# Two transformer layers as one row of 64 turns, with norm and feed-forward between the turns and the mask added by the matrix engine

## The chip, the cores and the metric

The kernel runs on one core of one Trainium2 chip. Its engines are PE (matrix products; PEld are its weight loads), DVE and ACT (elementwise work, reductions, activations; both read PSUM), POOL (elementwise work out of SBUF alone here) and SP (issues DMAs). Each has its own stream of instructions, executed in order; semaphores tie the streams together, and the program sets them by hand. The metric is the time of one execution in device microseconds.

## The reference

x has 32 samples of 128 tokens with 128 features. Two mixtures of experts come first (8 gated ones and a shared one; then 8 of which each token takes two) and are added to x. Then comes what the change touches:

```python
z = einsum('bsd,bdh->bsh', x, W[cat_ids]) + b[cat_ids]   # a matrix for each sample
for l in range(2):                                        # two layers
    h = shift_token(z)              # features 64..127 come from the token before
    q, k, v = split(h @ wqkv)       # 8 heads of 64
    q, k = rotary(l2norm(q) * qs), rotary(l2norm(k) * ks)
    sim = 8 * q @ k.T;  mask: i < j or i > j + 64
    z = z + (softmax(sim) @ v) @ wo
    h = layernorm(shift_token(z)) * lg + lb
    a, g = split(h @ w1 + b1)       # 341 + 341 features
    z = z + (a * gelu(g)) @ w2 + b2
out = x + z
```

## The kernel before

`mixtures` does the two mixtures, `inner_layers` the rest, and only the latter (with the semaphores of its weight loads) is changed. All its matrix products are in float32. xT and zT hold the states with features on the partitions, 4096 tokens long; a tile is 512 tokens, four samples.

The stages follow one another. First the eight tiles of the mixtures' result are loaded (`load_y`, on ACT's DMA queue), added by DVE, transposed by PE, added to xT, multiplied with each sample's matrix (`condition`) and written to zT by ACT with its bias (L1459). Then, for each layer:

- `attention`: a software pipeline over 32 samples. `step(l, k, p)` on each engine is one turn and works on several samples at once, each in another stage: LAG_T turns after its projections (L1206, L1211) a sample's q and k are transposed (L1261), LAG_S turns after come its scores (L1221), then the exponentials (L1373), the transposes of P (L1243), the values (L1233) and the output projection (L1251). DVE rotates q and k out of PSUM (L1487), adds the mask while it copies the scores to SBUF (L1494), finds the maxima (L1506), sums the squares (L1510), clips them (L1513), normalises P by the sums that ACT's exponentials accumulate (L1518, L1520) and copies half of the transposed P (L1501). POOL adds the two parts of the rotation (L1172), takes the power -1/2 of the sums (L1175) and scales q and k (L1179). V goes to SBUF and by DMA to the weights' place (L1146); it is the stationary operand of the values, two heads side by side in the array. The order of the groups in a turn is written out by hand on each engine. Turns 0 to 5 and those after the last sample's projections only fill and empty the pipeline.
- `norm`: when all 32 samples are through, DVE shifts and centres tile after tile, PE makes mean and variance with a matrix of ones (L1271, L1276), ACT squares, takes the logarithm of all tiles (L1419) and then the exponential (L1422).
- `feed_forward`: tile after tile, three pairs of matmuls up (L1285), gelu on ACT (L1435), the product on DVE (L1564), three matmuls down (L1294); in the last layer POOL adds xT (L1195), PE transposes (L1302), ACT copies (L1426), SP stores.

Between the layers, and between these parts, an engine waits for the last tile or sample of the part before. All eight PSUM banks are in use in attention and in feed-forward.

Of the kernel before, what the change touches and what calls it, by code (L numbers as in the profile page):

```python
# [16 lines left out]
BF16 = mybir.dt.bfloat16  # L17
# [37 lines left out]
LAYER_LOADS = 16 * LAYERS * (3 + len(CH))  # L55


LAG_H, LAG_T, LAG_S, LAG_E, LAG_PT, LAG_PV, LAG_WO = -2, 1, 2, 3, 4, 5, 6
# [13 lines left out]
def build_program(nc, a):  # L72
    with ExitStack() as ctx:
# [13 lines left out]
        layers_loaded = ctx.enter_context(nc.semaphore("layers_loaded"))  # L87
# [12 lines left out]
def mixtures(nc, a, ctx, xT, zT, xh, cst, wbig, idx, ps, y_rows, y_scattered, sel_loaded, layers_loaded, small):  # L100
# [143 lines left out]
    def _(sp):  # L244
# [117 lines left out]
        for l in range(LAYERS):  # L362
            at = W_QKV + l * 3 * INNER
            sp.dma_start(wbig[:, at:at + 3 * INNER], a["L1_ffn_wqkv"][l]).then_inc(layers_loaded, 16)
            at = W_O + l * INNER
            sp.dma_start(wbig[:, at:at + INNER].rearrange("p (j d) -> p j d", d=D),
                         a["L1_ffn_wo"][l].rearrange("(j p) d -> p j d", p=P)).then_inc(layers_loaded, 16)
            at = W_1 + l * 2 * HID
            sp.dma_start(wbig[:, at:at + 2 * HID], a["L1_ffn_w1"][l]).then_inc(layers_loaded, 16)
            for c, cw in enumerate(CH):  # L370
                at = W_2 + (l * len(CH) + c) * D
                sp.dma_start(wbig[0:cw, at:at + D], a["L1_ffn_w2"][l, c * P:c * P + cw, :]).then_inc(layers_loaded, 16)
# [654 lines left out]

def inner_layers(nc, a, ctx, xT, zT, xh, cst, wbig, ps, y_rows, y_scattered, sel_loaded, layers_loaded, small):
# [10 lines left out]
    onehot_done, bias_ready, bias_done = sem("onehot_done"), sem("bias_ready"), sem("bias_done")  # L1039
    z_mm, z_done = sem("z_mm"), sem("z_done")  # L1040
    y_loaded = [sem(f"y_loaded{k}") for k in range(4)]
# [3 lines left out]
    rope_read, ss_done, radd, ss_sum = sem("rope_read"), sem("ss_done"), sem("radd"), sem("ss_sum")  # L1045
    rnorm = sem("rnorm")
    qkn_ready, tq_ready, tk_ready = sem("qkn_ready"), sem("tq_ready"), sem("tk_ready")
    qT_ready, kT_ready = sem("qT_ready"), sem("kT_ready")
    s_mm, mask_done, max_done, exp_done = sem("s_mm"), sem("mask_done"), sem("max_done"), sem("exp_done")
    recip_done, pn_done = sem("recip_done"), sem("pn_done")  # L1050
    pt_ready = [sem("pt_ready0"), sem("pt_ready1")]
    pt_copied = [sem("pt_copied0"), sem("pt_copied1")]
    v_copied, o_ready, o_copied = sem("v_copied"), sem("o_ready"), sem("o_copied")
    wo_ready, resid = sem("wo_ready"), sem("resid")
    vst_loaded = [sem("vst_loaded0"), sem("vst_loaded1")]

    h2_ready, mean_ready, hc_done, lsq_done = sem("h2_ready"), sem("mean_ready"), sem("hc_done"), sem("lsq_done")
    var_ready, lnv_done, rstd_done = sem("var_ready"), sem("lnv_done"), sem("rstd_done")
    hn_done, hl_done = sem("hn_done"), sem("hl_done")
    fa_ready, fg_ready, gelu_done, hm_done = sem("fa_ready"), sem("fg_ready"), sem("gelu_done"), sem("hm_done")  # L1060
    dn_done, z2_done = sem("dn_done"), sem("z2_done")
    fin_done, fin_t, fin_c = sem("fin_done"), sem("fin_t"), sem("fin_c")
    out_stored = sem("out_stored")
# [4 lines left out]
    ones_d, eps = sb("ones_d", [P, P]), sb("eps", [P, 1])  # L1068
    minus_half = sb("minus_half", [P, 2 * HEADS])

# [3 lines left out]
    ss, rr = sb("ss", [P, 2, 2 * HEADS]), sb("rr", [P, 2 * HEADS])  # L1074
    qT, kT = sb("qT", [P, INNER]), sb("kT", [P, INNER])
    v_all, vst = sb("v_all", [P, NB, INNER]), sb("vst", [P, 2, INNER])
    smp = sb("smp", [P, 2, 2, HEADS, S])
    sm, prob = smp[:, 0], smp[:, 1]
    nmax, rsum, rinv = sb("nmax", [P, 2, HEADS]), sb("rsum", [P, 2, HEADS]), sb("rinv", [P, 2, HEADS])
    pT, oT = sb("pT", [P, HEADS, S]), sb("oT", [P, INNER])  # L1080
    h2 = sb("h2", [P, 2, TILE])

    fin = h2[:, 0, :]
    y_tok = smp[:, :, :, :, :].rearrange("p a b h s -> p (a b h s)").rearrange("p (n k q d) -> p n k q d", n=4, k=2, d=D)
    sel = xh[:, :].bitcast(F32)
    MIX_T = (4, 5)

# [576 lines left out]
```

## Time and profile before

| | us |
|---|---|
| median of 3 runs | 1690.83 (1688.44 to 1692.02) |
| the profiled execution | 1688.04 |
| its span, first to last instruction | 1686.3 |
| mixtures, to about | 890 |
| loading, mixing and conditioning, to the first shift | 913.6 |
| attention, norm, feed-forward of the first layer | 914 to 1297 |
| the same of the second layer, and the result | 1297 to 1686.3 |

Over the span PE is busy 92%, DVE 75%, ACT 62%, POOL 56%. These are averages over stages with different limits, so the stages have to be looked at one by one. An instruction's duration is longer than its distance from the next one of its engine, since neighbours overlap a little; where an engine is full, the distances count.

### The profile page before, as it was taken

The numbers are of one execution on the slowest core, as the hardware profiler recorded it, in microseconds if no ns is written. First come the engines' busy times: TensorE is split into PE (matmuls) and PEld (weight loads), VectorE is DVE, ScalarE is ACT, GpSimd is POOL, SyncE is SP. The second block draws the span as 40 slices with busy tenths as digits, with TensorE's granted clock in tenths as the row PEclk, the third lists the DMA queues.
The fourth block names the chain that finished last, engine by engine and source line by source line (L and its number), as shares of the span: only waits on it lengthen the run. The fifth ranks groups of instructions, "written<-read, shape, count | busy, mean of one in ns | idle before, by whom it ended". The sixth has DMA issues, their size and how long they took to land. (4 is left out here: it accounts for less than half of the span.)

```text
span 1686.3 us, 27266 instructions
## 1 busy us (share of the span) xinstructions
PE 1549.0 (92%) x8216; PEld 1137.1 (67%) x8216; DVE 1270.7 (75%) x1937; ACT 1052.5 (62%) x2539; POOL 939.3 (56%) x565
## 2 busy tenths in 40 slices
PE   7999999999999993999975899999788799999788
PEld 6888888888888872777753577777433477777533
DVE  6777777777777774777754799999544799999643
ACT  4555555555555551666643799898542699998542
POOL 4353447435734555466652888888000888888101
PEclk9999999999999996999997899999999899999999
DMA  7435222222312212355544000100000000001001
GB/s 209 174 133 196 97 90 87 75 66 62 116 55 66 72 32 85 100 154 164 159 155 115 7 32 31 37 31 31 20 0 7 13 32 31 31 31 38 20 7 44
DMA packets 102607, 122.45 MB, mean 73 GB/s; under 512 B 13771, under 2 KB 75701, under 8 KB 101237
## 3 DMA queue, kind: packets, MB, share of 16 engines
q1 hardware_dynamic: 85764, 90.27, 16.3%
q0 software_dynamic: 8304, 26.88, 5.0%
q10 hardware_dynamic: 8448, 4.20, 0.9%
q8 instruction: 44, 0.72, 0.2%
q14 instruction: 47, 0.38, 0.1%
HBM read 69.08 MB, written 35.46 MB: 62 GB/s over the span
## 5 line engine op out<-in xcount | busy, mean ns | idle before, releaser
L487 PE MATMUL ps<-xl,whi 128*128 128x512 f32 x898 | 333.5, 401 | 1.7 <-DVE xl L986 1.7
L676 ACT ACTIVATE hh<-ps 128x512 fp32r<-128x512 f32 x288 | 172.3, 598 | 251.8 <-DVE ps L770 251.8
L775 DVE TENSOR_TENSOR hl<-ps,hh 128x512 fp32r<-128x512 f32 x288 | 199.2, 692 | 122.0 <-ACT hh L676 117.7
L1172 POOL TENSOR_TENSOR wbig<-wbig 128x1024 f32<-128x1024 f32 x64 | 151.3, 2364 | 162.7 <-DVE wbig L1487 154.8
L487 PE MATMUL ps<-xh,whi 128*128 128x512 f32 x576 | 233.1, 405 | 5.3 <-DVE xl L788 3.1
L487 PE MATMUL ps<-xh,wlo 128*128 128x512 f32 x576 | 227.5, 395 | 0.0
L770 DVE TENSOR_TENSOR ps<-s_buf,ps 128x512 f32<-128x512 f32 x288 | 199.7, 693 | 28.1 <-PE ps L487 23.5
L414 POOL TENSOR_TENSOR zT<-zT,m_buf 128x512 f32<-128x512 f32 x64 | 82.8, 1293 | 246.7 <-DVE m_buf L781 246.4
L1175 POOL TENSOR_TENSOR rr<-ss,minus_half 128x16 f32<-128x16 f32 x64 | 186.2, 2910 | 42.9 <-DVE ss L1513 42.5
L1373 ACT ACTIVATE smp<-smp,nmax 128x128 f32<-128x128 f32 x512 | 198.5, 390 | 2.0 <-DVE nmax L1506 0.6
L487 PEld LDWEIGHTS ps<-xl,whi 128*128 128x128 f32 x898 | 166.8, 190 | 34.3 <-issue 2.0
L670 ACT ACTIVATE s_buf<-ps 128x512 f32<-128x512 f32 x288 | 172.3, 598 | 22.3 <-PE ps L487 22.3
L487 PE MATMUL ps<-hh,whi 128*128 128x512 f32 x357 | 140.6, 394 | 1.3 <-DVE hl L775 1.3
L487 PE MATMUL ps<-hl,whi 128*128 128x512 f32 x357 | 140.5, 394 | 0.0
L487 PE MATMUL ps<-hh,wlo 128*128 128x512 f32 x357 | 139.5, 391 | 0.0
L1206 PE MATMUL ps<-wbig,hT 128*128 128x512 f32 x256 | 128.8, 627 | 9.3 <-DVE wbig L1487 5.6
L487 PEld LDWEIGHTS ps<-xh,whi 128*128 128x128 f32 x576 | 108.9, 189 | 32.1 <-DVE hl L775 5.2
L433 POOL DMA_INDIRECT y_rows<-m_buf,stage x92 | 89.7, 975 | 72.3 <-DVE m_buf L992 42.8
L487 PEld LDWEIGHTS ps<-xh,wlo 128*128 128x128 f32 x576 | 109.0, 189 | 26.1
L1179 POOL TENSOR_TENSOR qkn<-wbig,rr 128x1024 f32<-128x1024 f32 x64 | 121.8, 1903 | 8.5 <-POOL rr L1175 0.2
L385 POOL TENSOR_TENSOR wlo<-stage,whi 128x1536 fp32r<-128x1536 f32 x35 | 122.8, 3509 | 2.8
L1233 PE MATMUL ps<-pT,vst 128*64 128x128 f32 x1024 | 101.0, 279 | 5.2 <-ACT oT L1401 5.2
(183 smaller groups left out, 3247.9 us busy)
## 6 DMA issues: line engine op xcount, KB each, us to landing
slot_rows<-wbig SPq DMA_DIRECT2D x10, 1690.0 KB, 7.9
vst<-v_all SPq DMA_DIRECT2D x64, 256.0 KB, 2.3
wlo<-low_w POOLq DMA_DIRECT2D x23, 704.0 KB, 4.6
stage<-L_cond_Wg SPq DMA_DIRECT2D x32, 256.0 KB, 2.7
stage<-L_cond_Wu SPq DMA_DIRECT2D x32, 256.0 KB, 3.1
stage<-L_cond_Wd SPq DMA_DIRECT2D x32, 256.0 KB, 4.1
stage<-slot_rows SPq DMA_DIRECT2D x23, 260.0 KB, 4.2
low_w<-low SPq DMA_DIRECT2D x16, 256.0 KB, 4.4
```

The source lines that it names most:

```text
L385: pool.tensor_tensor(lo, src, hi.bitcast(F32), ALU.subtract).then_inc(w_ready, 1)
L487: mm = pe.matmul(out, lhs[0:rows, cols], rhs, start=start and k == 0, stop=stop and k == 2)
L670: act.activation(s_buf[:, c % 2, :], ps[:, G[c % 2], :], ACT.Silu).then_inc(s_ready, 1)
L676: act.activation(hh[:, c, :], ps[:, U[c % 2], :], ACT.Copy).then_inc(hi_ready, 1)
L770: dve.tensor_tensor(ps[:, U[c % 2], :], s_buf[:, c % 2, :], ps[:, U[c % 2], :], ALU.mult).then_inc(h_ready, 1)
L775: dve.tensor_tensor(hl[:, c, :], ps[:, U[c % 2], :], hh[:, c, :].bitcast(F32), ALU.subtract).then_inc(lo_ready, 1)
L1172: pool.tensor_tensor(rot[:, :], t1[:, :], t2[:, :], ALU.add).then_inc(radd, 1)
L1175: pool.tensor_tensor(rr[:, :], ss[:, t.par], minus_half[:, :], ALU.pow).then_inc(rnorm, 1)
L1179: pool.tensor_tensor(qkn[:, :].rearrange("s (h d) -> s h d", d=DH), rot[:, :].rearrange("s (h d) -> s h d", d=DH), rr[:, :].unsqueeze(2).t ...
L1206: mm = pe.matmul(ps[:, QK + n, :], hT[:, t.par, :], wbig[:, w:w + INNER], start=True, stop=True)
L1233: mm = pe.matmul(ps[DH * (h % 2):DH * (h % 2) + DH, VO, (h // 2) * S:(h // 2 + 1) * S], vst[:, t.par, h * DH:(h + 1) * DH], pT[:, n, :], s ...
L1373: e = act.activation(prob[:, t.par, n, :], sm[:, t.par, n, :], ACT.Exp, bias=nmax[:, t.par, n:n + 1], accum_out=rsum[:, t.par, n:n + 1])
```

## The change

The two layers become one row of 64 turns (`TURNS` = 77 with those that run out), written out without loops. Sample n of layer l is turn 32 l + n; the norm and feed-forward of a tile of four samples are cut into pieces, each in its own turn from 9 turns after the tile's first sample on (`tile_in(t, phase)`, phases 0 to 8), in slots of PE's, ACT's and DVE's turn. The second layer's first samples start while the first layer's last tiles are still in the feed-forward. Mixing and conditioning of tiles 2 to 7 go into the first turns too; SP issues half of the loads of y.

In a turn: PE writes the mask (bf16) into the score banks as a first product with the identity and the scores accumulate on it; maxima and exponentials read PSUM. P is not normalised. V stays in SBUF with a column of ones beside each head, and the values are made with P stationary and V streaming, so that the output comes with tokens on the partitions and with its sums; DVE divides (`normalise_o`), PE transposes the output (`transpose_o`). The copies of q and k, and of P, are one instruction each. POOL clips the sums. The variance is made by columns (`variance`), its power by POOL, and PE spreads it over the partitions (`spread`). The bias of the norm goes into b1 (`first_bias`). Bank 7 (F) and bank 1 (F2, the second one of q and k) serve norm, feed-forward and conditioning.

```diff
-LAG_H, LAG_T, LAG_S, LAG_E, LAG_PT, LAG_PV, LAG_WO = -2, 1, 2, 3, 4, 5, 6
...
+LAG_H, LAG_T, LAG_S, LAG_E, LAG_PT, LAG_PV, LAG_WO = -2, 1, 2, 3, 4, 4, 5
...
+    def in_turn(t, lag):
+
+        n = t - lag
+        return n if 0 <= n < NS else None
+
+    def tile_in(t, phase):
+
+        k = t - T_MEAN - phase
+        return k // 4 if k % 4 == 0 and 0 <= k // 4 < NG else None
...
+        for k in range(ZR):
+            sp.wait_ge(y_scattered[k], 16 * BPT * len(range(k, NTILES, ZR)))
+        for g in range(NT):
+            sp.dma_start(y_tok[:, g, 0], y_rows[g * TILE:(g + 1) * TILE, :].rearrange("(q p) d -> p q d", p=P))\
+                .then_inc(y_loaded[g], 16)
...
+        def shifted(t, g):
...
+            pool.tensor_copy(h2[0:64, :], z[0:64, :]).then_inc(h2_ready, 1)
+            pool.wait_ge(h2_ready, 2 * g + 1)
+            pool.tensor_copy(h2[64:P, :].rearrange("p (b s) -> p b s", s=S)[:, :, 1:S],
+                             z[64:P, :].rearrange("p (b s) -> p b s", s=S)[:, :, 0:S - 1]).then_inc(h2_ready, 1)
...
+        def normalise(n):
+            pool.wait_ge(rope_read, n + 1)
+            at_least(pool, qkn_ready, n)
+            pool.tensor_tensor(rot[:, :], t1[:, :], t2[:, :], ALU.add).then_inc(radd, 1)
...
+            pool.tensor_tensor(rr[:, :], ssm[:, :], minus_half[:, :], ALU.pow).then_inc(rnorm, 1)
...
+            pool.tensor_tensor(qkn[:, :].rearrange("s (h d) -> s h d", d=DH),
+                               rot[:, :].rearrange("s (h d) -> s h d", d=DH),
+                               rr[:, :].unsqueeze(2).to_broadcast([P, 2 * HEADS, DH]), ALU.mult)\
+                .then_inc(qkn_ready, 1)
...
+        def scores(n):
+            pe.wait_ge(t_copied, n + 1)
+            at_least(pe, exp_done, n)
+            for half in range(2):
+                pe.matmul(ps[:, SC + half, :], ident_h[:, :], mask_h[:, :, :].rearrange("i n j -> i (n j)"), start=True,
+                          stop=False)
+            for k in range(HALVES):
...
+                    rows = slice(DH * half, DH * half + DH)
+                    mm = pe.matmul(ps[:, SC + half, k * S:(k + 1) * S], qT[rows, k * S:(k + 1) * S],
+                                   kT[rows, k * S:(k + 1) * S], start=False, stop=(k == HALVES - 1))
+            mm.then_inc(s_mm, 1)
...
+        def transpose_o(t, n):
...
+            at_least(pe, resid, n)
+            for j in range(HALVES):
+                mm = pe.transpose(ps[:, VO, j * S:(j + 1) * S], on[:, j * P:(j + 1) * P], ident)
+            mm.then_inc(ot_ready, 1)
...
+        def values(n):
+            pe.wait_ge(pt_copied, n + 1)
+            for k in range(HEADS):
+                at = k % HALVES * (DH + 1)
+                mm = pe.matmul(ps[:, X + k // HALVES, at:at + DH + 1], pT[:, k, :], vst[:, n % RING, head(k), :],
+                               start=True, stop=True)
+            mm.then_inc(o_ready, 1)
...
+        def variance(g):
+            pe.wait_ge(lsq_done, g + 1)
+            at_least(pe, hm_done, 3 * g)
+            for j in range(BPT):
+                mm = pe.matmul(ps[:, F, j:j + 1], lsq[:, j * S:(j + 1) * S], ones_d[:, 0:1], start=True, stop=True)
+            mm.then_inc(var_ready, 1)
+
+        def spread(g):
+            pe.wait_ge(rstd_done, g + 1)
+            for j in range(BPT):
+                mm = pe.matmul(ps[:, F, j * S:(j + 1) * S], rstd[:, j:j + 1].to_broadcast([P, P]), ident, start=True,
+                               stop=True)
+            mm.then_inc(rstd_ready, 1)
...
+        def gate(g, c):
+            w = W_1 + g // NT * 2 * HID + HID + c * P
...
+                pe.wait_ge(hl_done, g + 1)
+            if c == 1:
+                pe.wait_ge(gelu_done, 3 * g + 1)
+            pe.matmul(ps[0:CH[c], F2 if c == 2 else F, :], wbig[:, w:w + CH[c]], hln[:, :], start=True, stop=True)\
+                .then_inc(fg_ready, 1)
...
+        def up(g, c):
+            w = W_1 + g // NT * 2 * HID + c * P
+            if c == 0:
+                pe.wait_ge(gelu_done, 3 * g + 2)
+                at_least(pe, fin_c, last_layer(g))
+            if c == 2 and g + 1 < NG:
+                pe.wait_ge(hc_done, g + 2)
+            if c == 2:
+                pe.wait_ge(hm_done, 3 * g + 1)
+            pe.matmul(ps[0:CH[c], F2 if c == 1 else F, :], wbig[:, w:w + CH[c]], hln[:, :], start=True, stop=True)\
+                .then_inc(fa_ready, 1)
...
+        def down(g):
+            pe.wait_ge(hm_done, 3 * g + 3)
+            for c, cw in enumerate(CH):
+                w = W_2 + (g // NT * len(CH) + c) * D
+                mm = pe.matmul(ps[:, F2, :], wbig[0:cw, w:w + D], hm[0:cw, c, :], start=(c == 0), stop=(c == len(CH) - 1))
+            mm.then_inc(dn_done, 1)
...
+        def slot_one(t):
+            for phase, do in ((4, lambda g: up(g, 0)), (5, lambda g: up(g, 2)), (2, spread), (3, lambda g: gate(g, 1))):
+                g = tile_in(t, phase)
+                if g is not None:
+                    do(g)
...
+        def slot_two(t):
+            user = [g for g in (tile_in(t, 4), tile_in(t, 6), tile_in(t, 3)) if g is not None]
+            if user or t < NT - 1:
+                if t < NS:
+                    pe.wait_ge(rope_read, t + 1)
+                else:
+                    second_bank_read(t)
+            for phase, do in ((4, lambda g: up(g, 1)), (6, down), (3, lambda g: gate(g, 2))):
+                g = tile_in(t, phase)
+                if g is not None:
+                    do(g)
+            if t < NT - 1:
+                condition(t + 1, F2)
+
+        def slot_three(t):
+            for phase, do in ((0, mean), (1, variance), (2, lambda g: gate(g, 0))):
+                g = tile_in(t, phase)
+                if g is not None:
+                    if g == 0 and phase == 0:
+                        pe.wait_ge(b1_done, 1)
+                    do(g)
...
+        transpose_mix(0, 5)
+        transpose_mix(1, 6)
+        condition(0, 3)
+        pe.wait_ge(mask_set, HALVES + 1)
+        pe.wait_ge(layers_loaded[0], LOADS[0])
...
+        for t in range(TURNS):
+            n = in_turn(t, 0)
+            if n is not None:
+                projections(t, n)
+            n = in_turn(t, LAG_S)
+            if n is not None:
+                scores(n)
+            n = in_turn(t, LAG_T)
+            if n is not None:
+                transpose_qk(t, n)
+            slot_one(t)
+            n = in_turn(t, LAG_WO)
+            if n is not None:
+                transpose_o(t, n)
+            n = in_turn(t, LAG_PT)
+            if n is not None:
+                transpose_p(t, n)
+            slot_two(t)
+            n = in_turn(t, LAG_WO)
+            if n is not None:
+                out_proj(n)
+            n = in_turn(t, LAG_PV)
+            if n is not None:
+                values(n)
+            slot_three(t)
 
...
+        def exps(n, heads):
...
+            if heads[0] == 0:
+                act.wait_ge(max_done, n + 1)
+                at_least(act, pt_ready, n - 1)
+            for k in heads:
+                e = act.activation(prob[:, n % 2, k, :], ps[:, SC + k // HALVES, k % HALVES * S:(k % HALVES + 1) * S], ACT.Exp, bias=nmax[:, n % 2, k:k + 1])
...
+        for g in range(NT):
+            act.dma_start(y_tok[:, g, 1], y_rows[T + g * TILE:T + (g + 1) * TILE, :].rearrange("(q p) d -> p q d", p=P))\
+                .then_inc(y_loaded[g], 16)
...
+            g = tile_in(t, 3)
+            if g is not None:
+                if g == 0:
+                    act.wait_ge(b1_done, 1)
+            exps(in_turn(t, LAG_S + 1), (4, 5, 6, 7))
+            if g is not None:
+                gelu(g, 0)
+            n = in_turn(t, 0)
+            if n is not None:
+                squares(n)
+                copy_v(n)
+            n = in_turn(t, LAG_T)
+            if n is not None:
+                copy_qk(n)
+            if g is not None:
+                gelu(g, 1)
+            n = in_turn(t, LAG_WO)
+            if n is not None:
+                copy_o(n)
+            m = tile_in(t, 1)
+            if m is not None:
+                square_rows(m)
+            n = in_turn(t, LAG_H)
+            if n is not None:
+                shift(n)
+            if g is not None:
+                gelu(g, 2)
+            exps(in_turn(t, LAG_S), (0, 1, 2, 3))
+            if t < NT - 1:
+                condition(t + 1, F2)
...
-                at_least(dve, exp_done, t.n - 1)
-                dve.tensor_tensor(sm[:, t.par], ps[:, SC:SC + 2, :].rearrange("i h (n j) -> i (h n) j", j=S),
-                                  cst[:, C_MASK:C_MASK + S].unsqueeze(1).to_broadcast([P, HEADS, S]), ALU.add)\
-                    .then_inc(mask_done, 1)
...
-                dve.wait_ge(mask_done, t.n + 1)
-                dve.tensor_reduce(nmax[:, t.par], sm[:, t.par], AX.X, ALU.max, negate=True).then_inc(max_done, 1)
...
-                dve.wait_ge(exp_done, t.n + 1)
-                at_least(dve, pn_done, t.n - 1)
-                dve.reciprocal(rinv[:, t.par], rsum[:, t.par]).then_inc(recip_done, 1)
-                dve.wait_ge(recip_done, t.n + 1)
-                dve.tensor_tensor(prob[:, t.par], prob[:, t.par],
-                                  rinv[:, t.par].unsqueeze(2).to_broadcast([P, HEADS, S]), ALU.mult).then_inc(pn_done, 1)
...
+        def normalise_o(n):
+            dve.wait_ge(o_ready, n + 1)
+            at_least(dve, ot_ready, n)
+            o = ps[:, X:X + 2, 0:HALVES * (DH + 1)].rearrange("i a (n e) -> i a n e", e=DH + 1)
+            rv = rinv[:, :].rearrange("i (a n) -> i a n", a=2)
+            dve.reciprocal(rv, o[:, :, :, DH]).then_inc(recip_done, 1)
+            dve.wait_ge(recip_done, n + 1)
+            dve.tensor_tensor(on[:, :].rearrange("i (n a d) -> i a n d", a=2, d=DH), o[:, :, :, 0:DH],
+                              rv.unsqueeze(3).to_broadcast([P, 2, HALVES, DH]), ALU.mult).then_inc(o_normed, 1)
+
+        def residual(n):
...
+        def maxima(n):
...
+            dve.tensor_reduce(nmax[:, n % 2], ps[:, SC:SC + 2, :].rearrange("i h (n j) -> i (h n) j", j=S), AX.X, ALU.max,
+                              negate=True).then_inc(max_done, 1)
...
+        def copy_p(n):
...
+            dve.tensor_copy(pT[:, :, :].rearrange("j n i -> j (n i)"), ps[:, X:X + 2, :].rearrange("s n d -> s (n d)"))\
+                .then_inc(pt_copied, 1)
...
+        for t in range(TURNS):
+            n = in_turn(t, LAG_PV + 1)
+            if n is not None:
+                normalise_o(n)
+            n = in_turn(t, LAG_WO + 1)
+            if n is not None:
+                residual(n)
...
+            n = in_turn(t, 0)
+            if n is not None:
+                rotate(n)
+                sum_squares(n)
+            g = tile_in(t, 2)
+            if g is not None:
+                scaled(g)
+            n = in_turn(t, LAG_PT)
+            if n is not None:
+                copy_p(n)
...
+            g = tile_in(t, 4)
+            if g is not None:
+                product(g, 0)
+                product(g, 1)
+            g = tile_in(t, 5)
+            if g is not None:
+                product(g, 2)
+            n = in_turn(t, LAG_S)
+            if n is not None:
+                maxima(n)
+            g = tile_in(t, 6)
+            if g is not None:
+                add_down(g)
```

## Rows read from the trace of the kernel before

**Rows 1.** Busy time by stage; columns: stretch, length, busy (count) per engine, PEclk, DMA.
```profile
914.00:972.00 58.00, 43.27 (x233) 26.38 (x234) 43.57 (x52) 37.27 (x110) 43.74 (x19) 0.85 0.04 14
972.00:1180.00 208.00, 207.23 (x1595) 152.65 (x1594) 206.20 (x282) 187.73 (x614) 183.75 (x77) 1.00 0.09 33
1180.00:1203.00 23.00, 17.38 (x161) 15.24 (x159) 11.68 (x18) 12.83 (x47) 2.17 (x2) 1.00 0.10 36
1203.00:1229.00 26.00, 16.18 (x32) 5.26 (x32) 13.80 (x28) 14.29 (x22) 0.00 (x0) 0.95 0.00 0
1229.00:1297.00 68.00, 65.18 (x144) 26.35 (x144) 31.05 (x46) 20.55 (x32) 0.00 (x0) 0.97 0.00 0
1297.00:1347.00 50.00, 34.74 (x174) 20.61 (x175) 36.19 (x43) 30.34 (x87) 37.17 (x16) 0.86 0.03 11
```

**Rows 2.** Timeline of PE's weight loads, one turn: start, us, engine, instruction, count, idle before.
```profile
1064.41 0.97 PEld L1221 LDWEIGHTS ps<-kT,qT 64*128 64x128 f32 x16 [0.76 <-issue]
1065.50 1.34 PEld L1233 LDWEIGHTS ps<-pT,vst 128*64 128x64 f32 x16
1067.01 0.86 PEld L1243 LDWEIGHTS ps<-cst,smp 128*128 128x128 f32 x8 [0.17 <-issue]
1067.84 0.97 PEld L1251 LDWEIGHTS ps<-oT,wbig 128*128 128x128 f32 x8
1068.73 0.91 PEld L1261 LDWEIGHTS ps<-cst,qkn 128*128 128x128 f32 x8
1069.60 0.30 PEld L1206 LDWEIGHTS ps<-wbig,hT 128*128 128x128 f32 x2
...
1072.38 0.75 PEld L1221 LDWEIGHTS ps<-kT,qT 64*128 64x128 f32 x12 [0.76 <-issue]
```

**Rows 3.** The same timeline in the feed-forward, the same load of two tiles.
```profile
1238.92 0.19 PEld L1285 LDWEIGHTS ps<-v_all,wbig 128*128 128x128 f32 x1 [0.24 <-issue]
...
1246.65 0.19 PEld L1285 LDWEIGHTS ps<-v_all,wbig 128*128 128x128 f32 x1 [0.24 <-issue]
```

**Rows 4.** Timeline of PE in the mixtures, two matmuls in a row.
```profile
620.67 0.39 PE L487 MATMUL ps<-xl,whi 128*128 128x512 f32 x1
620.90 0.40 PE L487 MATMUL ps<-xh,wlo 128*128 128x512 f32 x1
```

**Rows 5.** The router's matmuls: count, ns least/median/most, first and last start.
```profile
L533 PE MATMUL ps<-gwT,zT x15: 170/256/256, 172.9 to 174.4; 128*128 128x8 f32 x15
```

**Rows 6.** Groups by line: out<-in, count | busy us, mean ns | idle before, releaser.
```profile
L1382 ACT ACTIVATE wbig<-ps 128x1024 f32<-128x1024 f32 x64 | 65.5, 1023 | 57.3 <-PE ps L1206 52.3 <-DVE ss L1510 5.0
L1487 DVE TENSOR_TENSOR wbig<-ps,tab_c 128x1024 f32<-128x1024 f32 x64 | 77.8, 1216 | 31.2 <-ACT wbig L1382 31.2
L1487 DVE TENSOR_TENSOR wbig<-ps,tab_s 128x512 f32<-128x512 f32 x128 | 81.7, 679 | 0.0
L1506 DVE TENSOR_REDUCE nmax<-smp 128x8 f32<-128x1024 f32 x64 | 77.4, 1210 | 0.1
L1435 ACT ACT_TABLE_LOAD x2 | 2.6, 1283 | 0.0
```

**Rows 7.** Timeline of ACT: conditioning, the first shift, and the last copy.
```profile
900.38 0.37 ACT L1459 ACTIVATE zT<-ps,biasT 128x128 f32<-128x128 f32 x1 [22.82 <-PE ps L1325]
...
905.29 1.14 ACT L1459 ACTIVATE zT<-ps,biasT 128x128 f32<-128x128 f32 x4 [0.19 <-PE ps L1325]
...
913.64 0.31 ACT L1359 ACTIVATE hT<-zT 64x128 f32<-64x128 f32 x1
...
1682.77 0.60 ACT L1426 ACTIVATE v_all<-ps 128x512 f32<-128x512 f32 x1 [1.80 <-PE ps L1302]
```

**Rows 8.** POOL's groups by line.
```profile
L1172 POOL TENSOR_TENSOR wbig<-wbig 128x1024 f32<-128x1024 f32 x64 | 151.3, 2364 | 162.7 <-DVE wbig L1487 154.8 <-POOL qkn L1179 0.5
L1175 POOL TENSOR_TENSOR rr<-ss,minus_half 128x16 f32<-128x16 f32 x64 | 186.2, 2910 | 42.9 <-DVE ss L1513 42.5
L1179 POOL TENSOR_TENSOR qkn<-wbig,rr 128x1024 f32<-128x1024 f32 x64 | 121.8, 1903 | 8.5 <-POOL rr L1175 0.2
```

More of the change, by code:

```diff
@@ L1046, in inner_layers @@
[L1046 to L1053, printed above, removed]
@@ L1189, in _ @@
         pool.wait_ge(const_done, 5)
-        for l in range(LAYERS):
-            attention(pool, l, step)
-        for g in range(NT):
-            pool.wait_ge(z2_done, (LAYERS - 1) * NT + g + 1)
-            at_least(pool, fin_t, g)
-            pool.tensor_tensor(fin[:, :], xT[:, tile(g)], zT[:, tile(g)], ALU.add).then_inc(fin_done, 1)
+        for t in range(TURNS):
+            g = tile_in(t, 0)
+            if g is not None:
+                shifted(t, g)
+            g = tile_in(t, 2)
+            if g is not None:
+                power(g)
+            g = tile_in(t, 3)
+            if g is not None and last_layer(g) >= 0:
+                sum_states(g)
+            n = in_turn(t, 0)
+            if n is not None:
+                normalise(n)
@@ new lines, in projections @@
+        def projections(t, n):
+            pe.wait_ge(hs_ready, 2 * n + 2)
+            at_least(pe, rope_read, n)
+            second_bank_read(t)
+            for k in range(2):
+                w = W_QKV + (3 * (n // NB) + k) * INNER
+                mm = pe.matmul(ps[:, QK + k, :], hT[:, n % 2, :], wbig[:, w:w + INNER], start=True, stop=True)
+            mm.then_inc(qk_ready, 1)
+            at_least(pe, resid, t - LAG_WO)
+            w = W_QKV + (3 * (n // NB) + 2) * INNER
+            pe.matmul(ps[:, VO, :], hT[:, n % 2, :], wbig[:, w:w + INNER], start=True, stop=True).then_inc(v_ready, 1)
@@ L1301, in result @@
             for j in range(BPT):
[L1302 removed]
+                mm = pe.transpose(ps[:, F, j * S:(j + 1) * S], fin[:, j * S:(j + 1) * S], ident)
             mm.then_inc(fin_t, 1)
[L1305 to L1318 removed]
@@ L1329, in _ @@
+        def slot_three(t):
[5 more added lines that the diff above has]
+                    do(g)
+            g = tile_in(t, 7)
+            if g is not None and last_layer(g) >= 0:
+                result(t, g)
         pe.wait_ge(onehot_done, 2)
-        pe.matmul(ps[:, 7, 0:NB], biases[:, :], onehot[:, :], start=True, stop=True).then_inc(bias_ready, 1)
+        pe.matmul(ps[:, F, 0:NB], biases[:, :], onehot[:, :], start=True, stop=True).then_inc(bias_ready, 1)
@@ L1343, in _ @@
-        pe.wait_ge(const_done, 5)
-        for l in range(LAYERS):
-            attention(pe, l, step)
-            norm(l)
-            feed_forward(pe, l, ffn)
-            down(l, NT - 1, 1)
-            down(l, NT - 1, 2)
-        result(NT - 2)
-        result(NT - 1)
+        transpose_mix(0, 5)
[3 more added lines that the diff above has]
+        pe.wait_ge(layers_loaded[0], LOADS[0])
+        pe.wait_ge(const_done, 5)
+        pe.wait_ge(bias_done, 1)
```

719 lines of the change are left out of this document (304 added, 415 removed).

## The prediction, made before the changed kernel was run

> **What bounds the kernel now.** I read the stages first, then one turn on PE, then the durations of the other engines' instructions.
>
> The change touches only what comes after the mixtures, from about 890 us on; what lies before is the same in both kernels. [rows 1] cut the first layer into stages. The attention loop (972 to 1180) has PE busy 207.23 of 208 and DVE 206.20: both are full. Around it little is full: the first six turns take 58 us with 43 of PE, the last turns 23 with 17, the norm 26 with 16; the feed-forward (68) is full on PE again. The second layer repeats this, its first six turns taking 50 us.
>
> A busy PE says little by itself, because its ends are modelled, so I read one turn in the order of its weight loads [rows 2]. From scores to scores it takes 7.97 us: scores 1.09, values 1.51, transposes of P 0.83, output projection 0.89, transposes of q and k 0.87, projections 2.78. Each group starts where the one before it ends, and no row names another engine as releaser. Turns of 7.97 alternate with turns of 8.30, in which DVE's copy of P is awaited. So 7.97 is PE's own floor, and DVE stands barely above it. In the feed-forward the same load returns after 7.73 us [rows 3]; a tile has nine 512-column matmuls of two passes each (each float32 matmul leaves two records), so a pass is 0.429 and a matmul 0.86. Any added PE work costs its full length; work taken from DVE gives back at most the 0.3 in every other turn.
>
> **The change, PE first, per turn.**
> - Mask: two bf16 matmuls of 512 columns. No row has that form. The one-pass 512-column matmul of the mixtures follows the next after 0.23 [rows 4], a float32 one takes 0.86 (two passes). I take 0.23, as bf16 matmuls (the router's) leave one record each in the trace and float32 ones two: 2 x 0.23 = 0.46. Ends 0.46 and 1.7; no row streams 512 columns faster.
> - Transposes of the normalised output, new: four, half of 0.87 [rows 2], so 0.44.
> - Values: 16 passes as before, but P is now the stationary operand (128 columns) and 65 columns stream. With 8 columns streaming, passes follow each other in 1.5/14 = 0.107 [rows 5], so the load sets it: 16 x 0.107 = 1.71 against 1.51, +0.20. Ends: -0.6 (0.055 each, were the load hidden) and +0.3 (0.11 each, as in the output projection).
> - All else of a turn stays. Base 7.97 + 0.46 + 0.44 + 0.20 = 9.07.
>
> A tile's norm and feed-forward fall into four kinds of turn, by phase modulo 4. Mean, six ups and gates and three downs: 0.86 each, 8.57 together. The variance becomes 8 passes of one column at 0.107 = 0.86 (before 0.86, no change); the spreading of the reciprocal deviation is new, 8 passes at 0.11 = 0.89. So:
> - kind 0: two ups, mean: 9.07 + 2.57 = 11.64
> - kind 1: up, variance: 9.07 + 1.72 = 10.79, and PE waits for DVE's copy of P, now 1024 columns (1.21) with only the output projection (0.89) to hide it: with handoffs +0.55 = 11.34
> - kind 2: spread, three downs, gate: 9.07 + 4.32 = 13.39
> - kind 3: two gates: 10.78
>
> Mean 11.79. PE is the bound in all four if the others keep pace, which I looked at by chain:
> - ACT and DVE: squares 1.02, rotation 1.22 + 2 x 0.68, sum of squares 1.21, copy of P 1.21, maxima 1.21 [rows 6], eight exponentials 2 x 1.14 by the bias activations of the same size out of PSUM [rows 7], then the next squares: 9.5, with the two products of kind 0 (0.7 each, as a 512-column DVE instruction) 10.9. Each is below its turn, by 0.7 at the least. Queued behind the maxima on DVE is only the add of the down product; behind ACT's wait for the maxima are the next turn's squares.
> - Tables: gelu now stands between exponentials in each of 16 tiles, so two loads per tile, 32 x 1.28 = 41 us [rows 6]. One falls ahead of the first gelu, while PE is still in kind 2's long slots, the other behind the last gelu, before the exponentials; in both places ACT would wait anyway. I take 0; with that cover gone 41.
> - POOL: 2.36 + 2.91 + 1.90 [rows 8], and the clip that comes from DVE, for which I allow 0.3: 7.5 per turn. In a turn of kind 0 it also makes the two shift copies of the norm, each half as long as the 2.36 addition, so 2.4 for both: 9.9 of 11.64; in kind 2 a power of 4 columns (16 take 2.91, so about 0.7). What it ends with is needed 4 us into the next turn: hidden.
> - Queues: SP loses 64 loads of the values and gets half of the y loads, ACT keeps the other half, all issued at once ahead of the first turn. The layers' weights are ahead of them on SP's queue, issued some 30 us earlier. I take 0.
>
> **Stages.** Start: before, the first shift waits for all eight tiles (913.6); now only for the first tile's four bias activations (900.4 and on [rows 7]), with one more tile of y ahead: the first projections at 902, 12 earlier. Turns 0 to 8 are a chain, not PE's sum: QK 1.71, squares 1.02, rotation 2.58, condition 0.9, its activations 1.14, three handoffs from PE of 0.2 each [rows 7] and the others together about 1, so 8.4, and 9.5 at the lower clock (the granted clock was 0.85 in the first six turns before [rows 1]); from turn 2 sums, maxima and four exponentials stand ahead of the activations: 11, then 11.6 with the copy of P. 2 x 9.5 + 2 x 11 + 3 x 11.6 + 11 (24 passes for the bias) + 9.8 = 97. Turns 9 to 12 lack ups and downs: 42. Turns 13 to 63: 13 x (11.64 + 11.34 + 13.39) + 12 x 10.78 + 2 for results = 604. Turns 64 to 76 run out: four turns with the last scores and two tiles' matmuls 33; then the last two tiles' chain from mean to result, some 20 steps, PE's 21 us of passes with 10 of others between: 31; from the last copy to the end 3.5 [rows 7]. Together 67.
>
> Sum: 902 + 97 + 42 + 604 + 67 = 1712 of span against 1686.3, so +26. The profiled execution lasted 1688.04 in all, 1.7 above its span; the median of the runs (1690.83) is 2.8 above that. Forecast 1712 + 1.7 + 2.8 = 1716 on the median's scale.
>
> The same from the other side: after the first shift PE's own work was 64 x 7.97 + 16 x 9.43 + 3 = 664 of 772 us, so 108 idle. After the change it is 64 x 9.07 + 16 x 10.32 + 15 (results, bias, conditioning) = 760 of 810, so 50 idle. The idle time saved (58) and the earlier start (12) don't pay for 96 of added work: +26.
>
> **Rivals.**
> 1. PE isn't at its floor, and the added work falls into gaps. Weight loads were busy 152.65 of 208 in the loop [rows 1], 73%. The Trainium skill, Perfetto Trace Analysis, Identifying the Most-Contended Engine, judges TensorE's headroom by LDWEIGHTS busy and not by matmul busy; by that a quarter of the loop would be free. In this kernel's terms: if the 1.1 us of a turn were hidden, 64 x 1.1 = 70 less: 1646; it decides between faster and slower from 0.4 us per turn on. Against it: the exact 7.97 of the unstalled turns, and the 0.429 passes, in which a load of 0.19 leaves the loads under half busy while nothing fits between [rows 3]. Chance 0.12.
> 2. The idle ends are shorter than I have them: turns 0 to 8 at the 8.3 of the second layer's first six (75 instead of 97) and no wait in kind 1 (-7): 1687. Chance 0.13, half of it just inside no change or faster.
> 3. A wait takes the place of PE: the chain from squares to exponentials exceeds the turn, or the table loads lie open. The loads alone give 41: 1757; half a microsecond more per turn gives 32: 1748. For it: kind 0 has only 0.7 to spare and every handoff counts twice in so long a chain. By the Trainium skill, ScalarE: Activation LUTs, Rules for kernel authors, functions of one table set are to be done together before switching, at 2.7 us a switch; 32 of these open would be an estimated 86. The 1.28 of the rows is the load alone. Chance 0.2.
>
> **Numbers.** Forecast 0.55 (1697 to 1740), rival 3 0.2, rival 2 0.13, rival 1 0.12. Range 1680 to 1752: the lower end takes most of rival 2, the upper one the half microsecond of rival 3; the bounds on the values' passes (-0.6 x 64 = -38) lie in rival 1. About 0.2% (3.4 us) can be told from no change. Faster 0.17, same 0.07, slower 0.76.
>
> **What would show it.** Right: turns of 10.8 to 13.4 us on PE in the order given, weight loads with few releasers but the copy of P in kind 1; mask matmuls 0.23 apart, value passes 0.107; DVE well under 90% busy; table loads in ACT's idle time; first projections near 902, turn 64 near 1645. Wrong: value passes near 0.06, turns under 11.2 (rival 1), idle PE behind exponentials or gelu (rival 3), or turn 9 before 985 (rival 2).

## The result and the profile after

The kernel after takes 1750.01 us (median of 4 runs, 1746.39 to 1752.13) against 1689.63 of the kernel before in the same session: ratio 1.0356 (95% interval 1.0329 to 1.0384), 60 us slower where 26 were forecast. The direction and the range held; the size was missed by 34. The profiled execution has a span of 1744.7, 33 above the forecast 1712, and nearly all of the miss lies in it.

The sum of the prediction, held against the starts of turns in that trace (a turn starts with its projections; the 64th has none and starts with the mask product of its scores, at 1667.6):

| | forecast | after |
|---|---|---|
| to the first projections | 902 | 902.7 |
| turns 0 to 8 | 97 | 106.4 |
| turns 9 to 12 | 42 | 45.6 |
| turns 13 to 63 | 604 | 612.9 |
| turn 64 to the end | 67 | 77.1 |
| span | 1712 | 1744.7 |

So 24 of the 33 are at the two ends and in the turns next to the first one, 9 in the 51 full turns. The view of busy time by stage, which answers to [rows 1], with the same columns (stretch, length, busy and count of PE, PEld, DVE, ACT, POOL, granted clock, DMA):

```profile
902.00:1009.00 107.00, 85.69 (x510) 59.99 (x517) 59.22 (x78) 52.35 (x132) 65.14 (x35) 0.89 0.06 14
1009.00:1055.00 46.00, 43.13 (x295) 31.87 (x299) 29.41 (x40) 27.87 (x63) 31.85 (x20) 1.00 0.00 1
1055.00:1665.00 610.00, 602.05 (x3883) 428.75 (x3932) 407.99 (x550) 357.39 (x790) 413.39 (x249) 1.00 0.01 3
1665.00:1745.00 80.00, 63.01 (x319) 40.89 (x320) 24.56 (x40) 22.48 (x44) 10.08 (x10) 0.91 0.05 14
```

In the full turns PE is busy 602 of 610, DVE two thirds of the time: PE alone is the bound, where before DVE stood beside it. PE is busy 794 us after the first shift (the four rows added) and idle 49; the prediction's account from the other side had 760 and 50. The idle time came out as forecast, so what the forecast lacks is busy time of PE. The last column but two shows one place to look: the granted clock is 0.89 and 0.91 at the two ends, 1.00 between them.

One full turn of kind 1 in the order of its weight loads, as in [rows 2]:

```profile
1308.46 0.19 PEld L1226 LDWEIGHTS ps<-wbig,hT 128*128 128x128 f32 x1 [0.24 <-issue]
1308.88 0.10 PEld L1232 LDWEIGHTS ps<-mask_h,ident_h 128*128 128x128 bf16 x1 [0.24 <-issue]
1309.31 0.10 PEld L1232 LDWEIGHTS ps<-mask_h,ident_h 128*128 128x128 bf16 x1 [0.33 <-issue]
1309.84 0.97 PEld L1237 LDWEIGHTS ps<-qkT 64*128 64x128 f32 x16 [0.42 <-issue]
1310.93 0.86 PEld L1247 LDWEIGHTS ps<-cst,qkn 128*128 128x128 f32 x8
...
1315.56 1.86 PEld L1280 LDWEIGHTS ps<-vst,pT 128*128 128x128 f32 x16 [0.59 <-DVE pT L1601]
1317.35 0.97 PEld L1293 LDWEIGHTS ps<-ones_d,room 128*128 128x128 f32 x8
1318.24 0.30 PEld L1222 LDWEIGHTS ps<-wbig,hT 128*128 128x128 f32 x2
...
1321.45 0.97 PEld L1237 LDWEIGHTS ps<-qkT 64*128 64x128 f32 x16 [0.42 <-issue]
```

From scores to scores 11.61 (1309.84 to 1321.45), forecast 11.34; the other kinds take 11.75, 13.47 and 10.88 (forecast 11.64, 13.39, 10.78). The values take 1.79 (to 1317.35; forecast 1.71), and the wait for DVE's copy of P is there with 0.59 (forecast 0.55). No other engine is named in the turn.

ACT's table loads, by groups (columns as in [rows 6]):

```profile
L1471 ACT ACT_TABLE_LOAD x15 | 19.2, 1283 | 0.3
L1490 ACT ACT_TABLE_LOAD x15 | 19.2, 1283 | 0.3
```

Thirty switches, 38 us of ACT's time, and PE's row of a full turn shows no wait for them.

### The profile page after: what moved, and what is told of

The parts are those of the page before. It is cut to its first block and busy times, and to the rows that moved or that the text cites. A ratio compares the mean times of both kernels' runs of the same rounds, so it can differ in the third digit from the quotient of the medians.

```text
span 1744.7 us, 25967 instructions
## 1 busy us (share of the span) xinstructions
PE 1632.2 (94%) x8785; PEld 1233.1 (71%) x8848; DVE 1172.9 (67%) x1790; ACT 956.3 (55%) x1889; POOL 990.8 (57%) x677
## 5 line engine op out<-in xcount | busy, mean ns | idle before, releaser
L1471 ACT ACTIVATE prob<-ps,nmax 128x128 f32<-128x128 f32 x512 | 140.6, 383 | 130.7 <-DVE nmax L1577 130.5
L1171 POOL TENSOR_TENSOR rr<-ssm,minus_half 128x16 f32<-128x16 f32 x64 | 187.6, 2931 | 5.3
L1589 DVE TENSOR_TENSOR wbig<-ps,tab_c 128x1024 f32<-128x1024 f32 x64 | 78.4, 1225 | 159.4 <-ACT wbig L1456 159.4
L1478 ACT ACTIVATE qkT<-ps 128x1024 f32<-128x1024 f32 x64 | 65.6, 1025 | 121.8 <-PE ps L1247 121.8
L1280 PE MATMUL ps<-vst,pT 128*128 128x65 f32 x1024 | 123.5, 274 | 7.7 <-DVE pT L1601 7.7
L1280 PEld LDWEIGHTS ps<-vst,pT 128*128 128x128 f32 x1024 | 119.4, 192 | 11.4 <-DVE pT L1601 11.3
```

Of the source, the lines that this page charges most:

```text
L1171: pool.tensor_tensor(rr[:, :], ssm[:, :], minus_half[:, :], ALU.pow).then_inc(rnorm, 1)
L1280: mm = pe.matmul(ps[:, X + k // HALVES, at:at + DH + 1], pT[:, k, :], vst[:, n % RING, head(k), :], start=True, stop=True)
L1471: e = act.activation(prob[:, n % 2, k, :], ps[:, SC + k // HALVES, k % HALVES * S:(k % HALVES + 1) * S], ACT.Exp, bias=nmax[:, n % 2, k:k ...
```

## The experiments

Each was run beside the kernel before; ratios are to it, and gains in us are differences of ratio to 1.0356, times 1690. All change the kernel after, unless said.

**Do the added PE passes cost their full length?**

```diff
-            for half in range(2):
-                pe.matmul(ps[:, SC + half, :], ident_h[:, :], mask_h[:, :, :]..., start=True, stop=False)
```

> The kernel after without the two mask products (the mask is left out of the computation). Theory, PE's passes set the 51 full turns and chains over several engines set the two ends: the two products take 2 x 0.215 = 0.43 us of each full turn, so 51 x 0.43 = 22 us less, and 0 to 5 less at the ends, where the products stand ahead of the scores in the chain: 1723 to 1728. Rival, the products run in gaps of PE and the 60 us come from waits: less than 5 us are gained.

1726.91 us, ratio 1.0222 (1.0174 to 1.0271): 23 less. The loads of V's last pass and of the scores, first in the kernel after, then without the mask:

```profile
1333.54 0.19 PEld L1226 LDWEIGHTS ps<-wbig,hT 128*128 128x128 f32 x1 [0.24 <-issue]
...
1334.92 0.97 PEld L1237 LDWEIGHTS ps<-qkT 64*128 64x128 f32 x16 [0.42 <-issue]
```

```profile
1274.26 0.19 PEld L1226 LDWEIGHTS ps<-wbig,hT 128*128 128x128 f32 x1 [0.24 <-issue]
1275.21 0.97 PEld L1234 LDWEIGHTS ps<-qkT 64*128 64x128 f32 x16 [0.76 <-issue]
```

1.38 against 0.95: the two products take 0.43. Four full turns take 45.98 instead of 47.70 where the clock stays up, which is 0.43 a turn, so all of it comes back. Rival 1 falls: though the weight loads are busy only 428.75 of 610 us, these passes don't hide. The Trainium skill, Perfetto Trace Analysis, Identifying the Most-Contended Engine, judges TensorE's headroom by MFU and by the busy share of LDWEIGHTS, which is 70% here; in this trace that share left no room for the two products. (In this profile the span fell by 17.5 only; seven of its turns were 1.7 longer, see the last section.)

**Do the table loads lie open?**

```diff
-            act.activation(gl[0:cw, c, :], ps[0:cw, ...], ACT.Gelu,
+            act.activation(gl[0:cw, c, :], ps[0:cw, ...], ACT.Identity,
```

> The kernel after with the identity in place of gelu, so that ACT changes its table in no turn (gelu is left out of the computation). Theory, the 32 table loads lie in ACT's idle time: no change in the full turns, at most 4 us at the end: 1746 to 1750. Rival, they lie open: 32 x 1.28 = 41 us less, 1709.

1746.22 us, ratio 1.0325 (1.0287 to 1.0364), its interval overlapping that of the kernel after; span 1744.4 against 1744.7, with one table load in place of 30. So the loads are hidden, and this half of rival 3 falls. The rule of the Trainium skill (ScalarE: Activation LUTs, Rules for kernel authors) to group functions by table set and to do all of one set before switching bears on ACT's own time, 38 us here; in this kernel, where PE is the bound, breaking it cost nothing that these runs can tell.

**Was there anything to win by relieving DVE?** In the kernel before:

```diff
-                dve.tensor_tensor(sm[:, t.par], ps[:, SC:SC + 2, :]..., cst[:, C_MASK:C_MASK + S]..., ALU.add)
+                dve.tensor_tensor(sm[:, t.par, :, 0:8], ps[:, SC:SC + 2, :]...[:, :, 0:8], cst[:, C_MASK:C_MASK + 8]..., ALU.add)
```

> The kernel before with DVE's addition of the mask cut from 128 to 8 columns per head (the mask is left out of the computation), so that DVE has about 1 us less work in each of 64 turns. Theory, PE is at its floor in the turns of 7.97 and DVE costs only the 0.33 of every other turn: 64 / 2 x 0.33 = 11 us less at the most, 1679 to 1690. Rival, DVE, 206 of 208 us busy, bounds the loop as much as PE does: 64 x 0.9 = 58 less.

1679.00 us, ratio 0.9936 (0.9916 to 0.9955), 11 less: the 0.33 of every other turn and no more, though DVE was 206 of 208 us busy [rows 1]. In its trace scores start at 1063.92, 1071.89, 1079.87 and 1087.84, 7.97 apart each time, so PE's floor is what remains. Moving the mask to PE bought at most these 11 for 64 x 0.43 = 28.

**What makes the first turns long?** One of them, in order of time on all engines:

```profile
958.74 3.56 PE L1222 MATMUL ps<-wbig,hT 128*128 128x512 f32 x4 [1.43 <-ACT zT L1507]
962.13 1.02 PE L1226 MATMUL ps<-wbig,hT 128*128 128x512 f32 x2
...
966.86 1.06 PE L1265 MATMUL ps<-cst,prob 128*128 128x128 f32 x8 [0.29 <-issue]
...
967.96 1.23 DVE L1601 COPY pT<-ps 128x1024 f32<-128x1024 f32 x1 [1.03 <-PE ps L1265]
...
969.10 1.22 DVE L1577 TENSOR_REDUCE nmax<-ps 128x8 f32<-128x1024 f32 x1
...
970.35 1.14 ACT L1471 ACTIVATE prob<-ps,nmax 128x128 f32<-128x128 f32 x4 [2.59 <-DVE nmax L1577]
971.37 1.16 ACT L1507 ACTIVATE zT<-ps,biasT 128x128 f32<-128x128 f32 x4
...
972.67 1.96 PE L1222 MATMUL ps<-wbig,hT 128*128 128x512 f32 x4 [1.23 <-ACT zT L1507]
...
974.47 1.02 PE L1226 MATMUL ps<-wbig,hT 128*128 128x512 f32 x2
```

The projections wait for ACT's conditioning, since it reads the second bank of q and k; the conditioning stands behind the exponentials, these behind the maxima, these on DVE behind the copy of P, and this waits for PE's transposes, late in PE's own turn. And the two projections of q and k take 3.4 us (958.74 to 962.13), those of the next turn 1.8 (972.67 to 974.47). The granted clock of these two stretches, last column but two:

```profile
958.70:962.10 3.40, 3.37 (x4) 1.51 (x5) 1.24 (x2) 0.92 (x4) 0.70 (x1) 0.52 0.00 0
972.70:974.50 1.80, 1.80 (x5) 0.84 (x6) 0.51 (x1) 0.86 (x4) 0.81 (x1) 1.00 0.00 0
```

The first is nearly all at the lower of the clock's two levels (1.2 instead of 2.4 GHz), the second at the higher; PE had waited 1.43 ahead of the one and 1.23 ahead of the other. Turns 3 and 4 start like the first (3.5 and 3.3). Two edits cut the chain at different places. The first gives tile k its conditioning in turn 4k - 6, when nothing else uses the bank:

```diff
+    def mixing_in(t):
+        k = (t + 6) // 4
+        return k if (t + 6) % 4 == 0 and 2 <= k < NT else None
...
-            if t < NT - 1:
-                condition(t + 1, F2)
+            g = mixing_in(t)
+            if g is not None:
+                condition(g, F2)
```

> The kernel after with the conditioning of a tile in the turn before it is needed (tile 1 ahead of the turns, tiles 2 to 7 in turns 2, 6, 10 to 22) in place of one in each of turns 0 to 6, where it takes the second bank of q and k, so that the next projections wait for ACT to read it. Theory, this wait makes the first turns long (8.6 to 14.1 us): turns 0 to 8 fall from 106 to 90 to 97 us and the whole to 1734 to 1741. Rival, the first turns are set by the way from the squares over POOL to the transposes: within 3 us of 1750.

1735.31 us, ratio 1.0271 (1.0253 to 1.0290), 14 less. By the traces the scores of turn 9 start at 1002.1 instead of 1012.2, so turns 0 to 8 take 96, and the rest is unchanged. So the wait for the conditioning makes the first turns longer by 10; how much of this is clock that stayed up in more of them, this run doesn't separate. The second edit moves the maxima:

```diff
+            if n is not None and not T_MEAN <= t < NS:
+                maxima(n)
             n = in_turn(t, LAG_PT)
             if n is not None:
                 copy_p(n)
```

> The kernel after, DVE taking the maxima ahead of the copy of P in turns 0 to 8 and from 64 on, and as before in between. Theory, the ends are chains and the maxima stand in them behind a copy that waits for PE's transposes: each of turns 4 to 8 and 64 to 66 is 1 to 4 us shorter, 8 to 20 us less in all, 1730 to 1742. Rival, the ends are bounded by other steps (POOL's power and scaling, PE's order): within 3 us of 1750.

1742.40 us, ratio 1.0311 (1.0274 to 1.0348), 8 less. By the traces 5 of them are won before turn 9: turn 6, at full clock in both, takes 10.9 instead of 12.3, and turn 5, whose projections now run at full clock too, 10.9 instead of 13.9. From the last projections to the end it takes 91.0, as before the edit (90.9). So the expectation holds at the start and fails at the end, whose chain runs elsewhere. Both edits together:

> The kernel after with the spread conditioning and the maxima ahead of the copy of P in the first and last turns. Theory, both shorten the same way (copy of P, maxima, exponentials, conditioning, next projections), so that the two gains (15 and 8) don't add up: 1729 to 1735. Rival, they are separate terms: 1727 or less.

1733.07 us, ratio 1.0269 (1.0236 to 1.0301). By the medians the gains don't add up (15, not 22); in the traces they do (turn 9's scores 14.4 earlier, where the two alone gave 10.1 and 5.1). Whether it is one way or two stays open.

**What makes the last turns long?** The row runs out with gaps on PE, and after some of them the passes are slow:

```profile
1678.24 0.38 PE L1232 MATMUL ps<-mask_h,ident_h 128*128 128x512 bf16 x1 [2.03 <-ACT prob L1471]
1678.55 1.90 PE L1237 MATMUL ps<-qkT 64*128 64x128 f32 x16
...
1697.27 2.08 PE L1299 MATMUL ps<-cst,rstd 128*128 128x128 f32 x8 [1.62 <-POOL rstd L1159]
...
1723.78 4.12 PE L1328 MATMUL ps<-room,wbig 128*128 128x512 f32 x6
```

Scores take 1.16 in the full turns, eight passes 1.06, six of the down product 2.7. To separate the clock from the gaps, transposes that compute nothing fill the gaps:

```diff
+        def keep_busy(passes):
+            for _ in range(passes):
+                pe.transpose(ps[:, QK, 0:S], ident, ident)
...
+            if g >= NG - 2:
+                keep_busy(13)
             pe.wait_ge(rstd_done, g + 1)
```

> The kernel after, with transposes of the identity into the free bank 0 (3 to 16 passes of 0.11 us) ahead of those PE groups of turns 65 to 77 that wait for another engine 0.78 to 2.03 us, so that PE isn't idle there; they compute nothing. Theory, the granted clock is 0.91 from turn 64 on because PE stands idle between its groups, and 80 us at 0.91 instead of 1.00 cost about 7: 4 to 8 us less, 1742 to 1746. Rival, the end is only a chain of handoffs: no gain, or slower by the passes that don't fit into the gaps.

1743.16 us, ratio 1.0312 (1.0280 to 1.0345), 7 less. The end, by stage, and the spread of the deviation with the passes ahead of it:

```profile
1664.00:1740.30 76.30, 71.00 (x436) 49.98 (x434) 26.73 (x43) 23.63 (x48) 12.34 (x11) 0.99 0.05 15
```

```profile
1695.45 1.62 PE L1230 MATMUL ps<-cst 128*128 128x128 f32 x13
1697.20 1.16 PE L1312 MATMUL ps<-cst,rstd 128*128 128x128 f32 x8
```

The clock is 0.99 instead of 0.91, the same product takes 1.16 instead of 2.08, and from turn 64's scores to the end it takes 70.8 instead of 76.8. So 6 of the 10 us that the end took too long go with the clock, shown by adding work.

**A version ahead of both.** Since PE's passes are the price, the next step was to remove some. With k stationary and q streaming the scores come out transposed; then the exponentials are P transposed, and neither PE's transposes of P nor DVE's copy is needed. Maxima along partitions aren't to be had, so they are left out: the mask is a minimum of the score and -3e38 or 80, exact as long as no score passes 80.

```diff
-                    mm = pe.matmul(..., qT[rows, k * S:(k + 1) * S], kT[rows, k * S:(k + 1) * S], start=False, ...)
+                    mm = pe.matmul(..., kT[rows, k * S:(k + 1) * S], qT[rows, k * S:(k + 1) * S], start=True, stop=True)
...
-            dve.tensor_reduce(nmax[:, n % 2], ps[:, SC:SC + 2, :]..., AX.X, ALU.max, negate=True)
+            dve.tensor_tensor(sm[:, n % 2], ps[:, SC:SC + 2, :]..., cst[:, C_MASK:C_MASK + S]..., ALU.min)
...
-            for k in heads:
-                e = act.activation(prob[:, n % 2, k, :], ps[...], ACT.Exp, bias=nmax[:, n % 2, k:k + 1])
+            e = act.activation(prob[:, n % 3, k, :], sm[:, n % 2, k, :], ACT.Exp)
```

> The kernel after with the scores made transposed (k stationary, q streaming), so that the exponentials are P transposed: no transposes of P on PE and no copy of P on DVE; no maxima, and the mask as a minimum on DVE while it brings the scores to SBUF (it clamps scores at 80, which this softmax doesn't reach). Theory, PE's passes set the turns: 0.83 (transposes of P) and 0.43 (mask) less in each of 64 turns, 81 us, and 0.5 less in the 16 turns that wait for the copy, 8: 1655 to 1665, ahead of the kernel before too. Rival, the chain from squares to exponentials or POOL takes over at turns of some 11 us: 1690 or more.

1664.13 us, ratio 0.9850 (0.9833 to 0.9866): faster than the kernel before. Four turns take 42.95 instead of 47.71, so 1.19 each; 1.26 and the wait for the copy were expected to go. A wait has come in its place (who waited for whom: us, times, longest):

```profile
PE ps L1268 <- ACT oT L1478: 14.5, 19, 1.2
```

Without the transposes of P nothing stands between PE's transposes of the output and the output projection that needs ACT's copy of them. Next, values and output projection one turn earlier (LAG_PV 3, LAG_WO 4):

> The kernel of the turned scores with values and output projection one turn earlier, so that the row is one turn shorter at its end. Theory, the end is a chain of turns, each some 9 us long there: 6 to 10 us less than the kernel of the turned scores. Rival, the exponentials, now one turn ahead of the values, make PE wait in every turn: slower by 10 us or more.

1658.94 us, ratio 0.9808 (0.9787 to 0.9828), 5 less in the median (6 to 10 were expected), though both profiled spans are 1657.5: the end is 3.9 shorter, but the scores of turn 13 start 4.2 later. 2.1 of that lie ahead of the first projections. Of the rest, turns 3 to 6 win 3.3 and turns 7 and 8 lose 5.6 (26.0 instead of 20.4). In these two the clock is low for some 10 us, behind the 24 one-column passes for the bias and a wait of 0.69 for ACT:

```profile
983.00:994.00 11.00, 10.31 (x34) 7.21 (x33) 2.84 (x12) 3.13 (x6) 6.94 (x6) 0.53 0.00 0
```

Without the shorter row the clock is 1.00 there; the next two kernels have the same slow pair of turns (26.0 each). With the spread conditioning too:

> The kernel of the turned scores and the shorter row, with the spread conditioning too. Theory, the gains add up, 8 to 15 us less than without the spreading: 1632 to 1650. Rival, with shorter turns the first turns are set by POOL's way, and spreading gives less than 3 us.

1654.80 us, ratio 0.9796 (0.9780 to 0.9813), 4 less, half of what was expected at the least, and the two intervals overlap. By the traces turns 0 to 8 take 95.1 instead of 95.4: up to turn 9 PE's wait for ACT's conditioning falls from 7.2 us to 1.3, and its wait for POOL's scaled q and k rises from 2.0 to 9.5. So the rival named POOL rightly: spreading wins next to nothing here. With the passes in the last gaps:

> The fastest kernel so far (turned scores, shorter row, spread conditioning), with the same passes in the gaps of its last turns. Theory: the granted clock there is 0.94 over 64 us, so 2 to 5 us less, 1650 to 1653. Rival: no gain, or slower by up to 5.

1654.39 us, ratio 0.9789 (0.9763 to 0.9814): no gain. The clock of the end rises from 0.94 to 1.00, but from turn 64's scores to the end it takes 62.9 instead of 63.9 only. That the passes lengthen the chain by what the clock gives is likely, and not tested. Last, the values ahead of the output projection on PE:

> The fastest kernel (turned scores, shorter row, spread conditioning, passes in the gaps of the last turns) with the values ahead of the output projection in PE's turn. Theory: its 16 waits of the output projection for ACT's copy of the transposed output (12 us together) are covered by the values: 9 to 12 us less, 1642 to 1646. Rival: V's next projection then waits for the sum of the output projection with zT, as long as the wait removed: within 3 us of 1654.

1635.26 us, ratio 0.9679 (0.9649 to 0.9708), 54 us ahead of the kernel before and 115 ahead of the change. From turn 25 on four turns take 41.72 instead of 42.96, before that 42.5. Turns 13 to 62 together take 526.5 instead of 539.6, which is 13 of the 19 us; 4 more lie in turns 0 to 12. More than the 12 of the waits came back; what the rest is, these traces don't settle.

## Why the prediction was wrong in size

- **PE's floor and the added passes**: right. Two mask products 0.43 (forecast 0.46), values 1.79 (1.71), the order and the wait of kind 1 as forecast. The full turns came to 11.93 on the mean of four instead of 11.79: 51 times 0.14 is 7 of the 9 in the table, and one turn at the lower clock (last section) is 1.7.
- **First projections** at 902.7 (902): right. Loads of y and weights made no new wait there. That it fits within 1 us is partly luck: in the profiles of the changed kernels above, which are alike or nearly so up to there, they come between 901.6 and 906.4.
- **Turns 0 to 8, 97**: this step failed by 9. The path was right, through the maxima and exponentials to the conditioning: moved away, the conditioning gives 10 back. Two terms of it were mis-sized. The clock was charged to the first two turns alone; in turns 3, 4 and 5 the two projections of q and k take 3.5, 3.3 and 3.4 instead of 1.8, so 4.9 in all. And the copy of P was 0.6 more per turn; in the trace it waits for PE's whole turn up to the transposes of P, and in turn 6, at full clock, it costs 1.4 (12.3 with it ahead of the maxima, 10.9 behind them). Turns 4 and 5, with both, take 14.1 and 13.9 instead of 11.6. Turn 7 is 2.3 over; there the transposes of P take 1.91 instead of 1.06, at the lower clock. How the 9 divides between clock and copy is read from the traces; the gaps of the first turns were not filled as those of the last were.
- **Turns 9 to 12, 42**: short by 4. I charged the wait for the copy of P to kind 1 alone; in turns 9 and 11 PE has nothing else to put there either, and the timeline shows it. In turns 9 and 10 there is 0.72 more ahead of the transposes of P. The profile names no releaser for it, but in the program they wait for ACT's copy of q and k, which ends at 1015.44, 0.10 before they start (in turn 4 the same wait is put down to that copy):

```profile
1014.42 1.02 ACT L1478 ACTIVATE qkT<-ps 128x1024 f32<-128x1024 f32 x1 [1.89 <-PE ps L1247]
...
1015.54 1.07 PE L1265 MATMUL ps<-cst,prob 128*128 128x128 f32 x8 [0.72 <-issue]
...
1017.92 2.00 PE L1280 MATMUL ps<-vst,pT 128*128 128x65 f32 x16 [0.42 <-DVE pT L1601]
```

- **Turns 64 to 76, 67**: this step failed by 10. Its PE passes were priced at full clock, which is 6 of the 10 by the filled gaps. And five turns, not four, come before the last tile's mean, which starts at 1716.1; they took 48.5 us in place of 33, while the last tile alone took 28.6, less than the 34.5 I had for it. The rest of the 10, the count of turns, is read from the trace and not tested.
- **Rivals**: 1 (headroom on PE) fell with the mask taken out, 3 (tables, or the chain of ACT and DVE in the full turns) with gelu taken out and with turns that stay PE's. Rival 2 had the ends shorter; they were longer. That 1750 lies inside the range is luck: the upper end of 1752 stood for half a microsecond more in every turn (rival 3), and the full turns have 0.14 more; what filled the range was the ends, which no rival had longer.
- **The other side**: idle time 50, measured 49, while busy time was 794 instead of 760. A pass at half the clock counts as busy, and I took full-clock passes for PE's work; by the clock of the two ends (0.11 of 107 us and 0.09 of 80) that is an estimated 19 of the 34 at the most. Some 6 more lie in the full turns; the rest isn't explained. So the agreement in idle time confirms nothing about the sum.

## What to carry to other kernels

Here an added pass on the bound engine cost its length, and relieving its full neighbour bought only the waits that the trace shows: price both from start-to-start distances. When stages become one pipeline, its fill and drain need a sum of their own, turn by turn, each with what its last wait stands behind and with PE at the clock of the gaps, not that of the full turns. And here a layout that makes a transpose needless (86 us) was worth more than any better place for the work (19 at the most).

## What the runs showed of the hardware beyond that

The lower clock shows in a full pipeline too. After a turn of kind 1, whose PE work ends with a wait of 0.4 for the copy of P, the values and eight passes of one column, the next projections' loads here follow each other in 0.85 instead of 0.43:

```profile
1079.02 0.34 PEld L1222 LDWEIGHTS ps<-wbig,hT 128*128 128x128 f32 x1 [0.52 <-issue]
1079.87 0.34 PEld L1222 LDWEIGHTS ps<-wbig,hT 128*128 128x128 f32 x1 [0.52 <-issue]
1080.72 0.34 PEld L1226 LDWEIGHTS ps<-wbig,hT 128*128 128x128 f32 x1 [0.52 <-issue]
```

From 1078.0 to 1081.0 the granted clock is 0.50, the lower level, and the turn is 1.7 longer. The same turns of the other tiles run at 1.00: it happens once in 13 in the kernel after, and seven times in the one without the mask (12.88 from scores to scores instead of 11.18). That is part of why the latter's profiled span shows less than its median; for the runs without a profile it isn't shown. The Trainium skill, TensorE: Matmul & The Clock Gate, What's actually happening, has the clock follow how busy PE was; the filled gaps above agree, with 0.99 against 0.91.
